# The scan of a state-space layer, begun on the first 768 of 2304 columns

## The diff under test

dt, B and C rows, the splits and the placing are made in three parts of 768 columns. Only the first part, and of the second all but its DMA placing, stands ahead of the scan; the third part's projection is issued behind the first two B rows, and its splits, with the DMA placing of the second and third part and of all rows for the reversed orders, fall within run 0. The copies of the C rows and of one part of the dt rows move from ScalarE to VectorE. ScalarE's order in run 0 is written out: the softplus of run 1, which stood between the first and the second block of states, is spread over the run, and the raw dt of run 2 is copied in run 0 in place of run 1. Two one-column activations (`WARM`) are added, an Exp ahead of the first softplus and a Sigmoid ahead of the first guard. Some buffers are laid elsewhere in the same memory. The core of the diff, without signals and most of the layout:

```diff
@@ -55,10 +55,12 @@
...
+DT_ROWS_BANK, XP_BANK = (0, 4, 4), (2, 0, 0)
...
 DT_AT, DT_USED = 9, 12
-FIRST_CUBIC_AT, FIRST_LOG1P_AT, FIRST_DLT_AT, FIRST_CUMSUM_AT = 5, 5, 6, 7
+FIRST_CUBIC_AT, FIRST_LOG1P_AT, FIRST_DLT_AT, FIRST_CUMSUM_AT, FIRST_UX_AT = 10, 10, 11, 12, 14
@@ -251,11 +257,13 @@
...
+        XP = A[11]
+        R1 = [A[8], A[9], A[8]]
+        HI, MID, LO = (u(at, L // 2).bitcast(bf16) for at in (YS, UX[1], YS + L // 2))
@@ -381,20 +390,30 @@
...
-                def place(part, rows):
-                    for p in range(4):
-                        sp.dma_start(PBC[32 * part:32 * part + 32, p, :], rows[32 * p:32 * p + 32, :])\
-                            .then_inc(pbc_in.sem, 16)
-                sp.wait_ge(hi_ready.sem, hi_ready.at(b))
-                place(0, HI)
-                sp.wait_ge(c_rows_ready.sem, c_rows_ready.at(b))
-                sp.dma_start(CD[:, :], RD[64:128, :]).then_inc(c_saved.sem, 16)
-                sp.wait_ge(mid_ready.sem, mid_ready.at(b))
-                place(1, MID)
-                sp.wait_ge(lo_ready.sem, lo_ready.at(b))
-                place(2, LO)
+                def place(part, rows, p, cols, done):
+                    sp.dma_start(PBC[32 * part:32 * part + 32, p, cols], rows[32 * p:32 * p + 32, cols])\
+                        .then_inc(done.sem, 16)
+                def place_rest(part, rows):
+                    for p in (0, 2):
+                        place(part, rows, p, third(1, 2), rest_placed)
+                def place_reversed(part, rows):
+                    for p in (1, 3):
+                        place(part, rows, p, third(0, 3), rest_placed)
+                sp.wait_ge(hi_ready.sem, hi_ready.at(b, 1))
+                place(0, HI, 0, third(0), b_placed)
+                place(0, HI, 2, third(0), c_placed)
+                sp.wait_ge(c_rows_ready.sem, c_rows_ready.at(b, 1))
+                sp.dma_start(CD[:, third(0)], RD[64:128, third(0)]).then_inc(c_saved.sem, 16)
+                sp.wait_ge(mid_ready.sem, mid_ready.at(b, 1))
+                place(1, MID, 0, third(0), b_placed)
+                place(1, MID, 2, third(0), c_placed)
+                sp.wait_ge(lo_ready.sem, lo_ready.at(b, 1))
+                place(2, LO, 0, third(0), b_placed)
+                place(2, LO, 2, third(0), c_placed)
                 sp.wait_ge(c_saved.sem, c_saved.at(b))
@@ -403,6 +422,18 @@
...
+                    if by_pool(t) == CRING:
+                        sp.wait_ge(hi_ready.sem, hi_ready.at(b))
+                        place_rest(0, HI)
+                        sp.wait_ge(c_rows_ready.sem, c_rows_ready.at(b))
+                        sp.dma_start(CD[:, third(1, 2)], RD[64:128, third(1, 2)]).then_inc(c_rest_saved.sem, 16)
+                        sp.wait_ge(mid_ready.sem, mid_ready.at(b))
+                        place_rest(1, MID)
+                        sp.wait_ge(lo_ready.sem, lo_ready.at(b))
+                        place_rest(2, LO)
+                        sp.wait_ge(c_rest_saved.sem, c_rest_saved.at(b))
+                        for part, rows in enumerate((HI, MID, LO)):
+                            place_reversed(part, rows)
@@ -573,21 +604,27 @@
...
-                silu_halves(0)
+                silu_straight(0)
+                silu_turned(0)
                 act.wait_ge(fconv.sem, fconv.at(b))
                 f(XS[2][0:64, :], u(ACC, L, 64), ACT.Silu, bias=one("convb", 64, 1)).then_inc(xs_ready.sem, 1)
                 f(image_t(XS[2][64:128, :]), image(U[64:128, ACC:ACC + L]), ACT.Silu,
                   bias=PK[64:128, PCOL["convb"][0] + 1:PCOL["convb"][0] + 2]).then_inc(xs_ready.sem, 1)
-                silu_halves(1)
+                silu_turned(1)
+                silu_straight(1)
@@ -630,33 +667,35 @@
...
+                def dt_rows_copied(k, bank):
+                    act.wait_ge(rd_psum.sem, rd_psum.at(b, k + 1))
+                    f(chunked(RD[0:XPD, third(k)]), two_chunks(bank, XPD), ACT.Copy).then_inc(rd_ready.sem, 1)
+                def split_hi(k, bank):
+                    act.wait_ge(xp_psum.sem, xp_psum.at(b, k + 1))
+                    f(chunked(HI[:, third(k)]), two_chunks(bank, 128), ACT.Copy).then_inc(hi_ready.sem, 1)
+                def split_mid(k):
+                    act.wait_ge(r1_ready.sem, r1_ready.at(b, k + 1))
+                    f(MID[:, third(k)], u(R1[k], PC), ACT.Copy).then_inc(mid_ready.sem, 1)
+                dt_rows_copied(0, DT_ROWS_BANK[0])
+                f(small(WARM, 128), small(ONE, 128), ACT.Exp)
                 raw_dt(0)
                 softplus_abs(0)
                 softplus_exp(0)
-                act.wait_ge(xs_ready.sem, xs_ready.at(b))
-                split_hi(0)
+                split_hi(0, XP_BANK[0])
                 softplus_square(0)
                 split_mid(0)
-                split_hi(1)
                 softplus_ln(0)
+                dt_rows_copied(1, DT_ROWS_BANK[1])
+                split_hi(1, XP_BANK[1])
                 split_mid(1)
-                raw_dt(1)
-                act.wait_ge(lo_ready.sem, lo_ready.at(b))
+                f(small(WARM + 1, 128), small(ONE, 128), ACT.Sigmoid)
                 for r in range(RUNS):
                     act.wait_ge(dlt_ready.sem, dlt_ready.at(b, r + 1))
                     act.wait_ge(cs_ready.sem, cs_ready.at(b, r + 1))
@@ -684,22 +723,54 @@
                             .then_inc(g_ready.sem, 1)
...
+                    def decays(k):
+                        for n in range(k * BLOCK, (k + 1) * BLOCK):
+                            decay(n)
+                    if r == 0:
+                        guards(0)
+                        decays(0)
+                        decays(1)
+                        guards(1)
+                        split_hi(2, XP_BANK[2])
+                        raw_dt(1)
+                        softplus_abs(1)
+                        split_mid(2)
+                        guards(2)
+                        act.wait_ge(lo_ready.sem, lo_ready.at(b))
+                        decays(2)
+                        decays(3)
+                        softplus_exp(1)
+                        softplus_square(1)
+                        act.wait_ge(b_placed.sem, b_placed.at(b))
+                        act.wait_ge(c_placed.sem, c_placed.at(b))
+                        act.wait_ge(rest_placed.sem, rest_placed.at(b))
+                        softplus_ln(1)
+                        raw_dt(2)
+                        guards(3)
+                        continue
                     ahead = r + 1 < RUNS
-                    for block_no in range(NSTATE // BLOCK):
-                        parts = (guard, decay) if block_no % 2 == 0 else (decay, guard)
-                        for part in parts:
-                            if r == 0 and block_no == 1 and part == decay:
-                                act.wait_ge(pbc_in.sem, pbc_in.at(b))
-                            for n in range(block_no * BLOCK, (block_no + 1) * BLOCK):
-                                part(n)
-                            if ahead and block_no == 0 and part == decay:
-                                if r >= 1:
-                                    raw_dt(r + 1)
-                                softplus_abs(r + 1)
-                            if ahead and block_no == 1 and part == decay:
-                                softplus_exp(r + 1)
-                                softplus_square(r + 1)
-                                softplus_ln(r + 1)
+                    guards(0)
+                    decays(0)
+                    if ahead:
+                        if r >= 2:
+                            raw_dt(r + 1)
+                        softplus_abs(r + 1)
+                    decays(1)
+                    if ahead:
+                        softplus_exp(r + 1)
+                        softplus_square(r + 1)
+                        softplus_ln(r + 1)
+                    guards(1)
+                    guards(2)
+                    decays(2)
+                    decays(3)
+                    guards(3)
@@ -893,35 +964,36 @@
                                   RD[32 * s:32 * s + XR, at + c0:at + c0 + cw], start=True, stop=True)
                     last.then_inc(dt_psum.sem, 1)
-                def dt_rows(c, g):
-                    return mm(PS[0:XPD, c, 0:CH], u(XP + 3 * XPM + g * XPD, XPD), XS[g][:, c * CH:(c + 1) * CH],
-                              start=(g == 2), stop=(g == 1))
+                def dt_rows(k, *groups):
+                    for g in groups:
+                        for c in (2 * k, 2 * k + 1):
+                            last = mm(PS[0:XPD, DT_ROWS_BANK[k] + c % 2, 0:CH], u(XP + 3 * XPM + g * XPD, XPD),
+                                      XS[g][:, c * CH:(c + 1) * CH], start=(g == 2), stop=(g == 1),
+                                      skip_group_check=True)
+                    return last
+                def b_c_rows(c):
+                    for g in range(3):
```

(144 more changed lines are left out.)

## The program it belongs to

```python
xs = jnp.stack([xf, xf[..., ::-1], xt, xt[..., ::-1]], axis=1)
dbc = jnp.einsum('bkcl,krc->bkrl', xs, x_proj_w)
dlt, b, c = (dbc[:, :, :R], dbc[:, :, R:R + N], dbc[:, :, R + N:])
dlt = jnp.einsum('bkrl,kdr->bkdl', dlt, dt_proj_w) + dt_proj_b[None, :, :, None]
dlt = jax.nn.softplus(dlt)
dA = dlt[..., None] * A_log[None, :, :, None, :]
phi = jnp.exp(-jnp.cumsum(dA, axis=3))
dbx = dlt[..., None] * jnp.swapaxes(b, 2, 3)[:, :, None] * xs[..., None]
h = phi * jnp.cumsum(dbx / (phi + 1e-12), axis=3)
y = jnp.einsum('bkdln,bknl->bkdl', h, c) + Ds[None, :, :, None]
```

## Baseline

| | before |
|---|---|
| time, median of 3 runs (lowest to highest) | 5275.95 us (5270.82 to 5278.44) |
| the profiled execution's own time | 5273.18 us |
| its span | 5271.4 us |
| VectorE (DVE) busy | 4409.1 us, 84% |
| GpSimd (POOL) busy | 3816.9 us, 72% |
| TensorE (PE) busy | 3660.5 us, 69% |
| ScalarE (ACT) busy | 3594.6 us, 68% |
| mean DMA rate | 58 GB/s |

### Profiler output for the unedited kernel

How to read it: one execution, slowest core, us unless ns; L and a number is a source line. 1 busy time by engine, 2 the same in 40 slices (tenths; PEclk the granted TensorE clock), 3 DMA queues, 4 the chain that set the end, 5 groups by cost and what they waited for, 6 DMA issues and landing times.

```text
span 5271.4 us, 52141 instructions
## 1 busy us (share of the span) xinstructions
PE 3660.5 (69%) x12456; PEld 1762.8 (33%) x12456; DVE 4409.1 (84%) x3865; ACT 3594.6 (68%) x4568; POOL 3816.9 (72%) x2252
## 2 busy tenths in 40 slices
PE   7766666668776666666877666666688766666668
PEld 4322222224532222222453222222245322222224
DVE  5499999995549999999554999999955499999995
ACT  4578888872457888887255788888624588888862
POOL 3199999991319999999132999999913199999981
PEclk9889999999888999999988899999998899999999
DMA  0122222220012222222001222222100122222210
GB/s 26 41 74 74 78 74 76 76 69 9 8 41 74 73 78 75 76 77 68 9 8 44 72 78 75 78 75 76 62 16 1 44 72 78 75 78 75 77 61 7
DMA packets 120206, 307.58 MB, mean 58 GB/s; under 512 B 24196, under 2 KB 24196, under 8 KB 118628
## 3 DMA queue, kind: packets, MB, share of 16 engines
q1 hardware_dynamic: 119428, 300.40, 18.9%
q10 hardware_dynamic: 448, 3.54, 0.2%
HBM read 290.87 MB, written 5.90 MB: 56 GB/s over the span
## 4 chain that ended last, share of the span: by engine, by line
issue 31%; PE 26%; DVE 24%; ACT 17%; POOL 1%; DVEq 1%; ACTq 1%; DMA 0%; SPq 0%; POOLq 0%
DVE work L1265 12%; PE psum L764 12%; DVE psum L1251 7%; ACT work L683 5%; ACT work L669 4%; PE psum L954 3%; PE psum L993 2%; ACT L669 2%; PE psum L827 2%; PE psum L936 2%; ACT small L681 1%; PE psum L811 1%; PE psum L919 1%; PE psum L898 1%; ACT work L601 1%
## 5 line engine op out<-in xcount | busy, mean ns | idle before, releaser
L471 POOL TENSOR_TENSOR work<-work 128x768 f32<-128x768 f32 x1152 | 2078.5, 1821 | 49.1 <-ACT work L683 49.1
L954 PE MATMUL psum<-work,packed_weights 128*128 128x512 f32 (+1 forms) x4608 | 1800.3, 516 | 122.8 <-DVE work L1226 31.3
L936 PE MATMUL psum<-b_c_split_rows,state_selectors 96*128 96x512 bf16 x3168 | 815.9, 343 | 1262.5 <-DVE work L1265 1123.6
L669 ACT ACTIVATE work<-work,neg_a 128x768 f32<-128x768 f32 x1152 | 1013.1, 927 | 670.3 <-PE psum L954 668.1
L486 POOL TENSOR_TENSOR work<-work,c_rows_spread 128x768 f32<-128x768 f32 x720 | 1322.1, 1836 | 202.7 <-DVE work L1265 202.1
L1265 DVE TENSOR_TENSOR_SCAN work<-work,small,psum 128x768 f32<-128x768 f32 x768 | 1389.3, 1809 | 42.5
L683 ACT ACTIVATE work<-work,small,neg_a 128x768 f32<-128x768 f32 x1152 | 1147.5, 1023 | 24.2
L1251 DVE TENSOR_TENSOR psum<-work,psum 128x768 f32<-128x768 f32 x1152 | 1084.3, 941 | 66.3 <-POOL work L471 61.5
L954 PEld LDWEIGHTS psum<-work,packed_weights 128*128 128x128 f32 x4608 | 831.5, 201 | 893.8 <-issue 754.5
L936 PEld LDWEIGHTS psum<-b_c_split_rows,state_selectors 96*128 96x128 bf16 x3168 | 201.0, 100 | 1855.1 <-DVE work L1265 1571.5
L1265 DVE TENSOR_TENSOR_SCAN work<-work,psum 128x768 f32<-128x768 f32 x384 | 671.4, 1748 | 7.6 <-ACT work L669 1.8
(11 more groups left out here) (154 smaller groups left out, 3541.0 us busy)
## 6 DMA issues: line engine op xcount, KB each, us to landing
c_rows_spread<-c_rows SPq DMA_DIRECT2D x1440, 192.0 KB, 3.4
b_c_split_rows<-work SPq DMA_DIRECT2D x48, 144.0 KB, 3.6
scan_input<-in_x SPq DMA_DIRECT2D x4, 864.0 KB, 6.4
out<-work ACTq DMA_DIRECT2D x4, 864.0 KB, 4.8
c_rows<-dt_and_c_rows SPq DMA_DIRECT2D x4, 576.0 KB, 5.0
packed_weights<-in_pack SPq DMA_DIRECT2D x1, 1139.5 KB
work<-in_xpw SPq DMA_DIRECT2D x4, 258.0 KB, 2.7
b_c_split_rows<-in_masks SPq DMA_DIRECT2D x4, 236.2 KB
```

What stands on the lines that cost most here:

```text
L471: nc.gpsimd.tensor_tensor(ring(G, t), ring(G, t), u(UX[r % 2], PC), ALU.mult)\
L669: f(ring(A, t), u(DL[r % 2], PC), ACT.Exp, scale=NA[:, k:k + 1]).then_inc(a_ready.sem, 1)
L936: last = mm(PS[:, bank + c0 // 512, 0:cw], spread, PBC[:, 2 * which + s, at + c0:at + c0 + cw], start=True, stop=True)
L954: last = mm(PS[:, Y_BANK + c0 // 512, 0:cw], ident, ring(A, t)[:, c0:c0 + cw], start=(n == 0), stop=(n == NSTATE - 1), skip_group_check=True)
```

## Measured

Change in run time: -0.77%.

The changed kernel takes 5233.74 us (median of 4 runs, 5230.05 to 5237.87), beside 5274.62 us for the kernel before (a fourth run of it included): a ratio of 0.9923, 95% interval 0.9906 to 0.9940. That is 41 us less where 95 were forecast, and outside the range.

The account below looks back on a forecast made before the run. VectorE was taken to bound later runs (busy 51.06 of 51.80 us in run 1); about 14 us ahead of the scan plus 9 in run 0 make 23 to 24 an image, 5276 - 95 = 5181 us, range 5145 to 5220.

Parts of the forecast that it names:

- The main cause of the gain: Ahead of the scan: softplus of run 0 at about 219, first scan at 232 to 234, about 14 us less an image.
- one split rather than four: Ahead of run 0's softplus on VectorE: one split stands there in place of four, part of the about 14 us.
- the second term: Within run 0: VectorE's 5.90 us wait and the late raw dt go; 55 to 57 us from 65.30, 9 us less.
- VectorE's extra work: VectorE takes on some 5 us of splits and copies, about 3 in run 0, which cannot fall much below 55 us.
- The way it could have ended slower: Run 0's last guards 30 us later than placed: gain of 24 becomes loss of 6 an image, 5300 us; slower, chance 0.04.

Follow-up runs that it names:

- run 0: Not a follow-up run: the scan's first run in each image, 65.30 us in the first image before the change, 61.2 after.
- run 1: Not a follow-up run: the scan's run after run 0 in each image, 52.16 us in the first image before the change, 55.8 after.
- run 2: Not a follow-up run: the scan's run after run 1; its raw dt is copied at 280.7 after the change instead of 301.2.

## Review

### Why the prediction was right in its sign and wrong in its size

**The main cause of the gain was named rightly.** The prediction put the first scan about 14 us earlier in an image, because a third instead of the whole of the dt rows and less of the splits stand ahead of run 0's softplus. (It wrote one split rather than four; in the traces VectorE has two split steps and a copy there in place of four split steps.) By the traces the scan comes 14.36 us earlier in each image (28.82 us after the convolution's last part is ready, against 43.18), 57.4 us in four. Less the 8.1 us by which the stretch ahead of the convolution's last part was longer, the first scan of the first image stands at 233.2 us, inside the 232 to 234 that the prediction gave. A run with 15 extra activations ahead of the first guard, which hold that scan back by 13.1 us an image, took 5285.2 us against 5270.5 us before; in its trace the way to the scan and the scans together are 2.0 us shorter than before the change, against 53.3 without the hold. So the early start is nearly the whole gain, and it reaches the end one for one.

**The step that failed is the second term: 9 us off run 0, with later runs as they were.** It rested on the stalls that the old order had, and these did go (VectorE's wait of 5.90 us for GpSimd was one). But it took the new order to be free of stalls of its own: 55 to 57 us with 52.8 us of VectorE work and some 3 more leave next to no time for waits. Measured, VectorE still stood idle for 6.8 us of run 0 (12.5 before), and for 4.3 of run 1 (0.9 before). Run 0 fell by 4.1 us in three images and 0.9 in the fourth, and run 1 grew by 3.6: together 117.0 us after, 117.5 before. Two holds were shown by runs:

- The third part's projection lies in the PSUM bank where y is summed. Until VectorE has split it, TensorE stands before its first sum (5.86 us), and the B and C rows queue behind it. With the split one piece earlier, run 0 alone fell by 2.8 us.
- Run 1's running sum comes late in run 0, so that ScalarE idles 6.6 us before run 1's guards and VectorE waits 3.4 us in run 1. With its last two steps one slot earlier, run 1 fell by 2.1 us and run 0 by 0.7.

With both edits the two runs took 111.2 us, 5.7 us less an image, and the time was 5202.7 us against 5273.3 before. That brings run 0 to 57.6 us, near the 55 to 57 that the prediction asked for; run 1 still stands 1.5 us above its old length, which no run explains.

**VectorE's extra work was a smaller cost than allowed for.** The prediction counted about 3 us of splits in run 0. They took 3.5 us, but VectorE's busy time there rose by only 1.6 us (52.77 to 54.38), since two of its softplus steps took 0.95 and 1.80 us instead of 2.59 and 2.61, and a third 1.68 instead of 0.95.

**The way it could have ended slower** was the last guards of run 0 coming 30 us late. They cost a wait of 1.4 us; with these guards put ahead of the raw dt of run 2, the two runs lost only 0.6 us together.

**What the prediction didn't count** are the stretches between the scans, whose work is the same. In this pair of profiles they took 1174.99 us before and 1191.86 after, 16.9 us more. By the medians the part is about 11 us: the stretches that the change alters, and the tail behind the last scan, give 52.2 us, and the times gave 40.9. What lengthened them is a lower granted clock of TensorE: the same matmuls kept it busy for 983.2 us in place of 962.0 (rows are in the last section). Whether the change is the cause stays open. A second set of runs of the changed kernel gave 42.5 us, nearly the same, with 1189.0 us in these stretches. But four of the five kernels with an edit had such sums of 1179 to 1184 us and the fifth had 1195.5, and within one execution of the kernel before two such stretches with the same work took 318.1 and 327.8 us.

So of the 95 us: the early start gave its 57, run 0 gave 13 in place of 36, run 1 and a little in later runs took 17, and the stretches between the scans, with the tail, took 18 in the profiled pair.

### What to carry to other kernels

When work is moved out of a start-up phase into the first pass of a loop, the start's gain can be taken at face value if later passes keep their length, but the first pass has to be checked queue by queue: which in-order engine now waits, before its next step, for the work that was moved in. Check the second pass too: an engine that had a long lead over the others may enter it with a short one. A stall that goes is worth its length only if nothing stands right behind it.

### What the runs showed of the hardware

The stretch ahead of the first image's scan has the same work in both kernels, yet took 8.1 us longer after the change. Busy time by stretch, from the start of the span, before:

```profile
0.00:204.41 204.41, 155.36 (x711) 99.91 (x712) 101.70 (x182) 87.12 (x140) 44.13 (x59) 0.92 0.06 18
```

After:

```profile
0.00:212.53 212.53, 164.91 (x711) 104.00 (x712) 101.68 (x182) 87.10 (x140) 44.07 (x59) 0.88 0.06 17
```

VectorE, ScalarE and GpSimd are busy for the same time to within 0.1 us. TensorE has the same 711 matmuls but is busy 9.6 us longer, at a granted clock of 0.88 instead of 0.92, so it spent more of the stretch at the lower of its levels, 1.2 instead of 2.4 GHz; TensorE idles for about a quarter of this stretch, between bursts of matmuls. The kernel before shows the same within one execution: the stretches ahead of the third and the fourth image's scan have the same 1035 matmuls and took 318.1 us at 0.90 and 327.8 at 0.88.

```profile
2514.57:2832.68 318.11, 263.19 (x1035) 158.77 (x1034) 168.65 (x201) 118.63 (x164) 57.27 (x59) 0.90 0.03 8
3825.34:4153.15 327.81, 273.95 (x1035) 163.16 (x1034) 168.64 (x202) 118.64 (x163) 57.27 (x59) 0.88 0.03 8
```

Over the eight profiles of this study the four stretches between the scans sum to anywhere from 1175 to 1196 us. A change worth 20 us in 5,000 is judged better by the stretches that it touches, which here repeat within 0.1 us from image to image (all but one run 0 of the kernel before), than by a single time.

A VectorE instruction of one kind on 128x768 elements, both inputs in SBUF, took 0.95 us in a slot in which GpSimd stood idle and 1.68 in one in which GpSimd was at work, and GpSimd's product that followed took 2.52 in place of 1.83. In the timeline of the changed kernel:

```profile
281.96 0.95 DVE L1288 SCALAR_TENSOR_TENSOR work<-work 128x768 f32<-128x768 f32 x1
...
284.13 3.58 POOL L502 TENSOR_TENSOR work<-work 128x768 f32<-128x768 f32 x2 [3.08 <-ACT work L722]
...
286.85 1.68 DVE L1293 SCALAR_TENSOR_TENSOR work<-work 128x768 f32<-128x768 f32 x1
287.67 2.52 POOL L517 TENSOR_TENSOR work<-work,c_rows_spread 128x768 f32<-128x768 f32 x1
```

The Trainium skill, SBUF — State Buffer, section "Who interferes with whom", says that a VectorE instruction with two SBUF inputs contends with a GpSimd instruction that reads SBUF; these rows agree with it. Steps moved to another slot thus change in length too: the two softplus steps of the run with the last guards ahead took 1.69 and 1.81 us.
